# Second stage in 44 tiles of 512 and 16 of 256 tokens, results turned back one tile later, the tile plan on GpSimd

**Profile.** How to read it: one execution, slowest core, us unless ns; L and a number is a source line. 1 busy time by engine, 2 the same in 40 slices (tenths; PEclk the granted TensorE clock), 3 DMA queues, 4 the chain that set the end, 5 groups by cost and what they waited for, 6 DMA issues and landing times.

```text
span 903.0 us, 18931 instructions
## 1 busy us (share of the span) xinstructions
PE 853.9 (95%) x4405; PEld 641.7 (71%) x4405; DVE 786.0 (87%) x3186; ACT 501.0 (55%) x1270; POOL 607.4 (67%) x671
## 2 busy tenths in 40 slices
PE   6999998999999999899899769999999999999993
PEld 4577675766676667576677547888888888888882
DVE  3699998998999899899899987989898989989883
ACT  2344353443444345344345337878787787878782
POOL 0267776776777677677677773766676766666666
PEclk8999999999999999999999889999999999999997
DMA  7335445344344434443442267777777776767660
GB/s 260 111 126 205 144 139 196 133 147 155 131 175 150 153 136 160 134 180 139 155 138 78 74 195 237 257 239 253 245 247 251 230 256 228 256 221 262 235 246 8
DMA packets 70422, 164.49 MB, mean 182 GB/s; under 512 B 10457, under 2 KB 45991, under 8 KB 57056
## 3 DMA queue, kind: packets, MB, share of 16 engines
q1 hardware_dynamic: 56320, 137.34, 44.1%
q0 software_dynamic: 13344, 26.26, 9.0%
q10 hardware_dynamic: 704, 0.37, 0.2%
HBM read 78.13 MB, written 29.62 MB: 119 GB/s over the span
## 4 chain that ended last, share of the span: by engine, by line
PE 40%; DVE 37%; issue 14%; ACT 4%; POOL 1%; SPq 1%; DMA 1%; POOLq 0%; DVEq 0%; ACTq 0%
DVE states L1134 7%; DVE decayed L1126 6%; PE ps_o L542 4%; PE ps_o L545 4%; PE ps_o L543 4%; DVE st L977 4%; DVE st L1076 4%; DVE v_t L1166 4%; ACT u_t L679 3%; PE ps_bu L545 3%; PE ps_bu L543 3%; PE ps_bu L542 3%; PE ps_h L564 3%; PE ps_h L554 3%; PE ps_ut L545 1%
## 5 line engine op out<-in xcount | busy, mean ns | idle before, releaser
L1308 POOL DMA_INDIRECT out<-xm,place_i x220 | 239.1, 1087 | 120.3 <-issue 93.7
L1251 POOL DMA_INDIRECT lists<-rows,dest x197 | 201.0, 1020 | 55.0 <-issue 47.4
L655 ACT ACTIVATE u_b<-ps_ht,nmr,rs 128x128 f32<-128x128 f32 x197 | 74.3, 457 | 267.9 <-DVE nmr L1105 267.9
L435 PE MATMUL ps_h<-xm,wm 128*128 128x512 f32 x392 | 179.7, 602 | 4.5 <-DMA wt<-w_tail 4.5
L1213 DVE TENSOR_TENSOR hidden<-xm,hidden 128x512 fp32r<-128x512 f32 x220 | 151.6, 689 | 13.2 <-ACT xm L735 10.3
L435 PEld LDWEIGHTS ps_h<-xm,wm 128*128 128x128 f32 x392 | 72.0, 194 | 77.1 <-issue 72.3
L449 PE MATMUL ps_o<-rhs_v,v_t 128*128 128x134 f32 x394 | 85.6, 299 | 20.2 <-DVE states L1134 19.2
L449 PEld LDWEIGHTS ps_o<-rhs_v,v_t 128*128 128x128 f32 x394 | 63.5, 192 | 48.3 <-issue 25.3
L1126 DVE SCALAR_TENSOR_TENSOR decayed<-states,lam,ps_bu 128x256 f32<-128x256 f32 x196 | 93.1, 475 | 0.0
L1236 POOL TENSOR_TENSOR ve<-mv,eps_t 128x4 f32<-128x4 f32 (+1 forms) x100 | 19.5, 195 | 106.2 <-DVE mv L1088 104.5
L1236 POOL TENSOR_TENSOR rows<-ve,half_t 128x8 f32<-128x8 f32 (+1 forms) x50 | 87.1, 1742 | 4.2
(11 more groups left out here) (190 smaller groups left out, 2070.4 us busy)
## 6 DMA issues: line engine op xcount, KB each, us to landing
w_t<-w_all SPq DMA_DIRECT2D x55, 1024.0 KB, 5.0
xm<-x_main SPq DMA_DIRECT2D x49, 1024.0 KB
xm<-lists SPq DMA_DIRECT2D x55, 264.0 KB
xt<-x_tail SPq DMA_DIRECT2D x49, 152.0 KB
out<-xm,place_i POOLq DMA_INDIRECT x220
lists<-rows,dest POOLq DMA_INDIRECT x197
raw<-w SPq DMA_DIRECT2D x12, 256.0 KB, 3.5
lists<-filler SPq DMA_DIRECT2D x7, 264.0 KB, 4.3
```

The lines of the kernel that those rows point to most:

```text
L435: pe.matmul(ps_h[:], wm[:, c, :], xm[:, XSLOT[q], c, :], start=(c == 0), stop=False)
L1251: pool.indirect_dma_start(out=lists, out_offset=bass.IndirectOffsetOnAxis(ap=dest[:, qs, t:t + 1], axis=0), in_=rows[:, qs, t, R_H:R_H + L ...
L1308: pool.indirect_dma_start(out=out, out_offset=bass.IndirectOffsetOnAxis(ap=place_i[:, v, j:j + 1], axis=0), in_=res[:, v, j, :], in_offset ...
```

**Timings so far.**

| what | value |
|---|---|
| median of three runs | 905.95 us (905.27 to 910.57) |
| profiled execution | 904.88 us, span 903.0 us |
| PE busy | 853.9 us, 95% |
| DVE busy | 786.0 us, 87% |
| ACT busy | 501.0 us, 55% |
| POOL busy | 607.4 us, 67% |

**Computes.**

```python
h = tok(x)                                  # 128 images: 196 patches of 588 numbers -> 128, plus a class token and positions
h = h + s5(layernorm(h))                    # a linear recurrence over the 197 tokens of each image
h = h + ffn(layernorm(h))                   # every token goes to one of six experts

def ffn(x):                                 # x: 128 images, 197 tokens, 128
    probs = softmax(x @ w_gating)           # 6 experts
    gate1, idx1 = max(probs), argmax(probs)
    gate1 = gate1 / (gate1 + second(probs) + 1e-9)
    xn = layernorm(x) * gamma
    return gate1 * (gelu(xn @ w1[idx1]) @ w2[idx1])   # 128 -> 512 -> 128, by the token's own expert
```

**Change tried.** The stage now has 60 tiles: the first 12 have 512 rows, and of the other 48 every third has 256. A tile is turned back in the tile after it instead of the second after it, into a bank of its own. The order of VectorE's work in a tile is new and differs for half tiles. Tiles are handled in six buffers instead of five; six tiles, with one set of weights, belong to the fullest expert; twelve plus six tiles at the start and six at the end are written out, the rest is a loop. The plan moves to GpSimd in two parts, before the first store and after the third, with its divisions done by adding and subtracting a large number. The last tile's results are stored as each 128 rows are ready.

```diff
-NT = (NTOK + E * (TILE - 1)) // TILE
-V = 5
-NT += -NT % V
+HALF = TILE // 2
+V = 6
+FIRST = 2 * V
+EARLY = V
+NF = (NTOK - E * (TILE - 1) + TILE - 1) // TILE        # 44
+NH = (NTOK - NF * TILE + E * (HALF - 1)) // HALF       # 16
+NT = NF + NH
...
-        ps_xt = ps_y = ps_h
+        ps_xt = ps_h
         ps_yt = [*ps_o, ps_rank]
...
+        ps_y = ps_yt[2]
+        def halved(k, v):
+            return v % 3 == 2 and not (isinstance(k, int) and k < FIRST)
+        def blocks(k, v):
+            return TJ // 2 if halved(k, v) else TJ
+        def width(k, v):
+            return 128 * blocks(k, v)
...
# TensorE
-            def begin(k, v, landed):
-                pe.wait_ge(w_tile_landed[v], landed)
...
-                first_layer(k, v, [0])
-                if not (isinstance(k, int) and k < 2):
-                    back(k - 2)
-                first_layer(k, v, [1])
+                first_layer(k, v, [0, 1])
...
+            def tile(k, v, g):
...
+                if not (fixed and k == 0):
+                    back(k - 1, (v - 1) % V)
+                if not (fixed and k == NT - 1):
+                    turn(k + 1, nv)
                 first_layer(k, v, range(2, FC))
...
-                if not (isinstance(k, int) and k == NT - 1):
-                    turn(k + 1)
-                else:
-                    back(k - 1)
...
# ScalarE
+            def tile(k, v, g):
+                if not (fixed and k == 0):
+                    copy_y(k - 1, (v - 1) % V)
                 for c in range(FC):
...
-                if not (isinstance(k, int) and k in (0, NT - 1)):
-                    copy_y(k - 1, (v - 1) % V)
...
# VectorE
+            def tile(k, v, g):
...
+                if halved(k, v):
+                    low(k, v, 0)
+                    low(k, v, 1)
+                    combine(k - 1, pv, range(behind // 2))
+                    low(k, v, 2)
+                    low(k, v, 3)
+                    if follows:
+                        turned_low(k + 1, nv)
+                    combine(k - 1, pv, range(behind // 2, behind))
+                    if prepares:
+                        normalise(k + 2, v2, g2, range(ahead))
+                else:
+                    low(k, v, 0)
+                    if combines:
+                        combine(k - 1, pv, range(behind))
+                    low(k, v, 1)
+                    low(k, v, 2)
+                    if prepares:
+                        normalise(k + 2, v2, g2, [0])
+                    low(k, v, 3)
+                    if follows:
+                        turned_low(k + 1, nv)
+                    if prepares:
+                        normalise(k + 2, v2, g2, range(1, ahead))
...
# GpSimd
+            def whole(x, scratch):
+                link(pool.tensor_scalar(scratch[:, 0], x, 0.5 / TILE - 0.5, None, ALU.add))
+                link(pool.tensor_scalar(scratch[:, 1], scratch[:, 0], 12582912.0, None, ALU.add))
+                link(pool.tensor_scalar(scratch[:, 2], scratch[:, 1], -12582912.0, None, ALU.add))
+                return scratch[:, 2]
...
+            def store_tile(k, v, g):
...
+                for j in range(blocks(k, v)):
+                    if last:
+                        pool.wait_ge(last_parts, j + 1)
                     pool.indirect_dma_start(
...
+                if fixed and k == 2:
+                    plan_halves()
+            plan_full()
             for_tiles(pool, store_tile)
```

More of the change, by code:

```diff
@@ L48 @@
 REGION = NTOK + TILE
-NT = (NTOK + E * (TILE - 1)) // TILE
-V = 5
-NT += -NT % V
+HALF = TILE // 2
[5 more added lines that the diff above has]
+NT = NF + NH
+assert NF - FIRST == 2 * NH and NT % V == 0
 LISTED = 132
@@ L64 @@
 C_BASE = C_WT + TQ * E
[L65 to L70, removed]
+C_EW = C_BASE + E
+C_ENDS = C_EW + E
+C_GRID = C_ENDS + E + 1
+C_HALF = C_GRID + MAXT
+C_K = C_HALF + NH
+C_KEY = C_K + NF
+C_PLACE = C_KEY + E
+C_END = C_PLACE + SEQ
 def build(nc, x_main, x_tail, w_main, w_tail, vecs, posT, b_ri, c_hp, c_ph, wg, w1, w2, consts, out):
@@ L167, in build @@
         its_base = sb("its_base", [1, 2, E])
[L168 to L171, removed]
+        early_i = sb("early_i", [1, 2], I32)
+        taken = sb("taken", [1, E])
+        count = sb("count", [1, E])
+        rounded = sb("rounded", [1, 4, E])
+        prefix = sb("prefix", [1, 4, 4 + E])
+        first_e = sb("first_e", [1, 2, E + 1])
+        jump = sb("jump", [1, E])
+        gap = sb("gap", [1, E, NF - EARLY])
+        passed = sb("passed", [1, 2, E, NF - EARLY])
+        thirds = sb("thirds", [1, 2, E // 2, NF - EARLY])
+        sums = sb("sums", [1, 3, 2, NF - EARLY])
+        capped = sb("capped", [1, E + 1])
+        used_e = sb("used_e", [1, 2, E + 1])
+        rest = sb("rest", [1, E])
+        rounded_h = sb("rounded_h", [1, 3, E])
+        prefix_h = sb("prefix_h", [1, 4, 4 + E])
+        first_h = sb("first_h", [1, 3, E + 1])
+        jump_h = sb("jump_h", [1, E])
+        gap_h = sb("gap_h", [1, E, NH])
+        passed_h = sb("passed_h", [1, 2, E, NH])
+        thirds_h = sb("thirds_h", [1, 2, E // 2, NH])
+        sums_h = sb("sums_h", [1, 4, 2, NH])
         start_i = sb("start_i", [1, NT], I32)
-        weights_f = sb("weights_f", [1, NT])
         weights_i = sb("weights_i", [1, NT], I32)
@@ L190, in build @@
         lt = in_patches(V * TJ * LISTED, "p (v j c) -> p v j c", v=V, j=TJ)
-        xn = in_patches(TJ * HID, "p (j c) -> p j c", j=TJ)
-        full = in_patches(FC * TILE, "p (c s) -> p c s", c=FC)
+        xn = h_t[:, 0]
         y_t = u_b[:].rearrange("p t b -> p (t b)")
         res = in_patches(V * TJ * HID, "p (v j c) -> p v j c", v=V, j=TJ)
+        full = [*(in_patches(TILE, "p (c s) -> p (c s)", c=1) for c in range(FC - 1)), raw[:, 0]]
         w_t = sb("w_t", [128, 3, 4, FC, 128], F32R)
@@ L269, in build, with weight_slot, stored_by @@
         XSLOT = [0, 1, 2, 0, 1, 2, 3]
-        SLOT3 = [0, 1, 0, 1, 2]
+        ps_y = ps_yt[2]
[5 more added lines that the diff above has]
+            return 128 * blocks(k, v)
+        def weight_slot(k, v):
+            return 2 if isinstance(k, int) and k < EARLY else v % 3
+        def stored_by(v, g):
+            if v % 3 == 2 and not (isinstance(g, int) and g * V < FIRST):
+                return g * (8 * TJ) + 8 * TJ * (FIRST // V + 1)
+            return g * (16 * TJ) + 16 * TJ
         def for_tiles(eng, step):
-            for v in range(V):
-                step(v, v)
-            with eng.Fori(1, NT // V - 1) as i:
+            for k in range(FIRST + V):
+                step(k, k % V, k // V)
+            with eng.Fori(FIRST // V + 1, NT // V - 1) as i:
                 first = i * V
@@ L279, in for_tiles @@
                     step(first + v, v, i)
-            for v in range(V):
-                step(NT - V + v, v)
+            for k in range(NT - V, NT):
+                step(k, k % V, k // V)
         LAST = NQ + 4
-        EARLY = V
-        assert (NTOK - 3 * TQ * B) // E >= EARLY * TILE
+        assert (NTOK - 3 * TQ * B) // E - TQ * B >= EARLY * TILE
         assert NQ // U == E + 1
@@ L383, in load_tile @@
                         sp.wait_ge(listed[q], 16 * TQ * (NQ // U) + (16 if q == U - 1 else 0))
[L384 to L393 removed]
+                if fixed and k == FIRST - 1:
+                    sp.wait_ge(plan_ready, 2)
+                if not (fixed and (k + 3 < EARLY or k + 3 >= NT)):
+                    vr = (v + 3) % V
+                    start = sp.value_load(start_i[0:1, at(k + 3)], min_val=0, max_val=E * REGION)
+                    wait(sp, combined, k - 2)
+                    load_rows(vr, blocks(k + 3, vr), start)
+                if not (fixed and (k + 2 < EARLY or k + 2 >= NT)):
+                    vw = (v + 2) % V
+                    w_from = weights_of(k + 2)
+                    wait(sp, down_done, k * FC)
+                    load_weights(weight_slot(k + 2, vw), w_from).then_inc(w_tile_landed[vw], 16)
             for_tiles(sp, load_tile)
             for v in range(V):
[L397 removed]
+                sp.wait_ge(stored[v], stored_by(v, NT // V - 1))
         @block.tensor
@@ L545, in split_product, with turn, back @@
                 return pe.matmul(out_ap, wh, xl, start=False, stop=stop)
-            def turn(k):
+            def turn(k, v):
                 pe.wait_ge(xn_ready, k + 1)
                 wait(pe, xtl_ready, k)
-                wait(pe, combined, k - 2)
-                for j in range(TJ):
+                for j in range(blocks(k, v)):
                     last = pe.transpose(ps_xt[:, j * 128:(j + 1) * 128], xn[:, j, :], ident)
                 last.then_inc(xt_ready, 1)
-            def back(k):
+            def back(k, v):
                 pe.wait_ge(yt_copied, k + 1)
-                if isinstance(k, int) and k >= NT - 2:
-                    pe.wait_ge(combined, k)
-                for j in range(TJ):
+                wait(pe, combined, k)
+                for j in range(blocks(k, v)):
```

(171 more changed lines are left out.)

199 lines of the change are left out of this document (74 added, 125 removed).

**Estimate beforehand.** Stage two was taken as bound by TensorE. Stage 3 us (up to 19), end about 2.5 us and first tiles 1 or 2 us were put together at some 12 us: 894 us, range 881 to 907.

**Outcome.** The kernel needs nearly the same time, 0.26% more.

The changed kernel takes 908.73 us, median of 20 runs, and the kernel before 906.0 us, median of 20 runs beside them: a ratio of 1.0026, 95% interval 1.0015 to 1.0038. It is slower by a quarter of a per cent. The profiled execution has a span of 905.1 us, against 903.0 us.

A forecast was written before the change was run, and what follows sets the result against it.

The forecast's parts named there:

- Half tile at 4.5 us: Stage two: VectorE's combining, normalising and low halves, with the next tile's low part, make a 256-column tile take 4.5 us.
- that chain: Stage two, half tile: gelu, low half, matmul is short of slack; up to 19 us gained if it hides.
- 6.25 us for a full one beside it: Stage two: a full tile next to a half one takes 6.25 us, as it turns back or ahead only half a tile.
- The midpoint: Whole kernel: some 12 us gained together, taking the half tile in the middle of its bounds.
- The first tiles: Start of stage two: the plan leaves VectorE for GpSimd, which has spare time, gaining 1 or 2 us.
- The end: Drain after 880 us: the last tile needs two stores instead of four, about 2.5 us less, and its parts leave earlier.
- The strongest way to the other side: VectorE's new order stalls full tiles to 6.6 us, half tiles 4.9; kernel 919 us; slower by over 1% had 0.12.

**Why the prediction was wrong.**

The forecast was 894 us, and the kernel took 908.73 us, 2.7 us more than before.

**The main cause: a half tile costs far more than half a tile, and holds up the tile behind it.** The 16 half tiles with the two full tiles beside each were to save three tiles' worth of columns, 19 us at TensorE's pace. Instead a group of two full tiles and a half one takes 17.52 us, where the same columns took 15.98 us before: 1.54 us lost in each of 16 groups, 25 us. Of the 1.54 us, 1.18 us lie in the half tile (4.38 us against 3.20 us, half of 6.39), 0.34 us in the full tile behind it (6.73 us) and 0.02 us in the one ahead. Shown on the chip: with 54 full tiles in the same new order and no half ones, the kernel took 896.31 us, 12.4 us under the changed kernel, although it streams 1,024 columns more. That difference holds the wait at the end too, of which more below. The stretch from tile 3 to the start of the last tile is free of it: 321.1 us with full tiles alone and 332.8 us with half ones, or 6.42 and 6.86 us for each 512 columns.

**What the loss consists of.** Two pieces were isolated, and they add up. With the turns of a half tile moved behind its four chunks, the half tile fell from 4.38 to 3.94 us and the kernel to 902.06 us. As changed, a half tile's first two chunks last only 0.7 us (six matmuls spaced 0.12 us); the turn back of the last tile's results waits for ScalarE's copy of them (in the group read it starts 0.26 us after the last matmul instead of 0.12 us), and then both turns stand ahead of the third chunk. ScalarE waits 0.5 us for that chunk in each half tile (5.5 us over eleven of them), and its late gelus hold the low halves, the last matmuls and the next tile's high part. With the turns behind the chunks this wait is 0.0 us. With three of four normalised blocks and one combined block left out in the half tile, the full tile behind it fell from 6.73 to 6.35 us and the kernel to 902.62 us: VectorE has to normalise a whole full tile at the end of a short one, and the next turn waits for it. With both, 895.98 us. The remaining 0.6 us a group (16.60 against 15.98 us) was not split by an edit. About half of it goes with the loop (16.66 us a group there, 16.34 us where the tiles are written out), for a reason that stays open.

**Half tile at 4.5 us: right in size, by luck in part.** It took 4.38 us. The pieces were right: VectorE's low half of 256 columns took 0.43 us (forecast 0.45), and matmuls of 256 columns follow each other after 0.12 us. But the 4.5 us was reached as the sum of VectorE's work, and that is not what sets the half tile: with 1.0 us of this work left out in each half tile it stayed at 4.38 us. Moving the turns brought it to 3.94 us. The forecast named that chain and ScalarE's copy ahead of it, and gave them no price.

**"6.25 us for a full one beside it": the step that failed.** The forecast took a full tile beside a half one as TensorE's own work with one turn halved, and let it wait for nothing. The mean of the two neighbours is 6.57 us: 6.41 us ahead of the half tile and 6.73 us behind it. The forecast named what VectorE must do in the time of a half tile, 4.5 us of work, and priced only the half tile by it. In the group read, VectorE started that work with the first gelus, 1.4 us into the half tile, and ended it 1.9 us into the tile behind, where a turn waits for it. With the turns moved and VectorE's blocks left out, the tile behind took 6.26 us: TensorE's own work there was priced rightly, and the wait was put at nothing. 32 full tiles at 0.32 us are 10 us: the stage gained 3 us in the sum and lost 5 us on the chip (12 x 6.4 + 16 x 17.52 = 357 us against 352 us).

**The midpoint: not supported.** The sum gave 3 us for the stage, 2.5 us for the end and 1 to 2 us for the first tiles, some 7 us. The forecast took 12, on the hope that part of the chain would hide; the middle of 3 and 19 us in place of the 3 would have made it 15. Nothing in the rows spoke for more than the sum.

**The first tiles: right in direction, and more than forecast.** 1 to 2 us were expected from taking the plan off VectorE; tiles 0 to 2 took 24.7 us instead of 28.4 us. How much of the 3.7 us is the plan's was not tested: before, TensorE also waited 0.91 us for the weights of tile 2, which the changed kernel doesn't load anew for its first six tiles. On GpSimd the second part of the plan costs nothing to be seen: with that part replaced by two instructions, the kernel took 908.63 us.

**The end: stores saved, and given back by a wait that no row had shown.** From the start of the last tile the stores landed 7 us earlier (13.6 us after it instead of 20.6 us), more than the 2.5 us forecast. Before, 13 stores were still to start then, now 8, and one follows the other after 1.28 us. In the kernel of 54 full tiles 10 were left and landed in 17.4 us, so that 3 us go with the new order and the rest of the change, and 4 us with the half tile at the end. But the drain that closes GpSimd's program ended 7.9 us after the stores had landed, before 0.8 us after, so that the stretch took 21.7 us, as before. Without these 7 us the kernel would have taken about 902 us (an estimate), inside the stated range, though the stage was priced wrongly. The long drain is not a matter of the half tiles or their plan alone: five kernels that issue 405 indirect DMAs (197 to the lists, 208 to the output) have it, one of them without the second part of the plan, and those with 413 and 417 have a short one. With eight more stores at the end, 413 in all, the changed kernel's drain ended 0.9 us after the last store was seen. All five kernels with the long drain also end with a tile of two stores, so whether the number decides, or how the last stores follow each other, stays open.

**The strongest way to the other side** was half of the truth. Slower full tiles were named, at 6.6 us, and the two neighbours came out at 6.57 us; but it was put down to VectorE's new order everywhere, and the full tiles without a half neighbour kept 6.37 us where they are written out (6.45 us in a loop of full tiles alone).

**What to carry to other kernels.**

When tiles of two sizes share a software pipeline, work done for the tiles ahead or for the one before doesn't shrink with the tile that happens to host it: sum each engine's work per step, then follow what spills over into the step behind, and price the group instead of the small tile. On a bound engine read the starts of its instructions, not its busy share: here TensorE showed 99% while each group lost 1.54 us. At the end of the program look at what the last instruction waits for, since saved stores are worth nothing if a drain takes their place.

**What the runs showed that was not expected.**

GpSimd's closing drain ended 7.8 to 7.9 us after SyncE had seen all stores in kernels with 405 indirect DMAs, and 0.8 to 0.9 us after in those with 413 and 417, in the changed kernel with nothing on any engine and no DMA in between. Its cost shows in the medians too: eight additional stores of 1.28 us made the kernel only 4.4 us slower.

Tiles in the loop took longer than the same tiles written out, in kernels of six tiles to a round: 6.45 against 6.37 us for a full tile, and 17.58 against 17.2 us for a group with a half one. In the kernel before, with five, there was no such difference. The reason was not looked for.

A matmul of 256 columns, with a weight load of its own, follows the one before after 0.12 us, half of the 0.23 us of 512 columns: the weight loads, whose rows last 0.19 us and overlap, add nothing to the spacing that these rows show. VectorE and ScalarE gain less from the smaller tile: 0.43 against 0.69 us, and for a gelu 0.39 to 0.42 against 0.60 us.
